# Two-layer Mamba-and-experts block on eight cores: the head of the first scan, with rows 0 to 3 of B spread by TensorE

## The diff under test

- Of unit 0, rows 0 to 3 of B no longer come from memory. TensorE spreads each by one matmul with a column of the identity, broadcast, as weights; VectorE copies two rows at a time from PSUM to `bb`. The store of B's rows remains, and rows 4 to 7, 8 to 11 and 12 to 15 are fetched one group after the other.
- The softplus of the three first dt blocks goes interleaved (Abs, Exp and Ln of three blocks in turn), and the first exp(A dt) stand behind it.
- ScalarE loads its silu table behind the rsqrt of the first norm; all six first taps stand ahead of the silus; dbc is copied out of PSUM by VectorE.
- The scaling of the z half of `w_in` stands behind the last convolution block, and the product of the z bias behind the transposes of C.
- Step -1 has its own order (`FIRST_ORDER`) and its own banks; the turns are new for all engines. The dynamic DMA scratch is 1024 in place of 2048.

```diff
@@ -61,9 +61,15 @@
 
 ORDER = ("Y3 Y4 Y5 DT3 DT4 O0 DT5 GN0 MU0 VAR0 O1 O2 M1.0 M1.1 Z0 Z1 XM0 XM1 M1.2 M1.3 Z2 Z3 XM2 XM3 M1.4 M1.5 Z4 Z5 XM4 XM5 W0 W1 XP0 CT0 M1.6 M1.7 W2 W3 Y0 M1.8 M1.9 Y1 W4 W5 M1.10 M1.11 Y2 M2.0 DT0 M2.1 DT1 M2.2 DT2")
 
+FIRST_ORDER = ("GN0 MU0 VAR0 XM0 XM1 XM2 XM3 XM4 XM5 SL0 XP0 DT0 DT1 BB0 DT2 BB1 SP0 BC0 DU0 DU1 BC1 DU2 CT0")
+FIRST_BANK = {"MU0": 6, "VAR0": 7, "XM0": 3, "XM1": 4, "XM2": 5, "XM3": 6, "XM4": 0, "XM5": 3, "XP0": 7,
+              "DT0": 6, "DT1": 7, "DT2": 5, "BB0": 0, "BB1": 1, "CT0": 6}
+FIRST_ROWS = ((0, 2), (2, 4))
+FIRST_LOGS = (5, 7, 8)
+
 AHEAD = 3
 
-WEAVE = {'pe': '11111111111111111111111111111111111111111111110000100 ...'
+WEAVE = {'pe': '11111111111111111111111111111111111111111111100100010 ...'
 
 
 def woven(name, operations, pieces):
@@ -715,6 +722,7 @@
             return (kind, name, int(i), event(int(i)))
 
         plan = [entry(word) for word in ORDER.split()]
+        first_plan = [("pre", word[:-1], int(word[-1]), None) for word in FIRST_ORDER.split()]
         order = [s for s in plan if s[1] != "GN"]
         NAC = 1 if SUMMED else 0
         NDB = len(psum) - NHT - NDA - NAC
@@ -752,6 +762,9 @@
                 kind, _, _, (event, at) = same[-1]
                 event.wait(eng, ALL[number[kind]], at)
                 return
+            if step == 0:
+                ((e_cc, 0), (e_dt, 1))[pos % NDB][0].wait(eng, ALL[0], (0, 1)[pos % NDB])
+                return
             same = [s for q, s in enumerate(order) if q % NDB == pos % NDB
                     and takes_part(s[1], number[s[0]] - 1)]
             if same:
@@ -765,10 +778,10 @@
             a, b = ROWS[q]
             if u.n:
                 e_v.wait(eng, ALL[u.n - 1], NS + b - 1)
-            if q == 0:
+            if q == (len(FIRST_ROWS) if u.n == 0 else 0):
                 e_bw.wait(eng, u)
-            if u.n == 0 and q >= 2:
-                e_bb[q - 2].wait(eng, u)
+            if u.n == 0 and q > len(FIRST_ROWS):
+                e_bb[q - 1].wait(eng, u)
             e_bb[q].inc_by(eng.dma_start(
                 bb[:, a:b, 0:u.T],
                 b_d[None, a:b, u.cols].to_broadcast([P, b - a, u.T])))
@@ -1242,11 +1255,14 @@
 
 
             def mu_stage():
+                mean = bank("MU", 0, v)[:, 0:v.T]
+
                 def pe(eng):
-                    bank_free(eng, units, "MU", 0)
+                    if v.n:
+                        bank_free(eng, units, "MU", 0)
                     for k in range(KC):
                         e_gn.wait(eng, v, k)
-                        ins = eng.matmul(bank("MU", 0)[:, 0:v.T], mean_w, xn[:, k, v.xcols],
+                        ins = eng.matmul(mean, mean_w, xn[:, k, v.xcols],
                                          start=(k == 0), stop=(k == KC - 1))
                         if k == KC - 1:
                             e_mu.inc_by(ins)
@@ -1308,17 +1326,48 @@
                 e_xc.inc_by(eng.activation(y, y, ACT.Silu), len(js))
 
 
+            def first_silu_stage():
+                def act(eng):
+                    for js in (range(0, 3), range(3, 5), range(5, KD)):
+                        silu_of(eng, js)
+                    exp_table(eng)
+                st[("SL", 0)] = {"act": act}
+
+
+            def first_rows_stage(i):
+                first, end = FIRST_ROWS[i]
+                out = bank("BB", i, v)[:, 0:(end - first) * v.T].rearrange(
+                    "p (n t) -> p n t", n=end - first)
+
+                def pe(eng):
+                    if i == 0:
+                        e_db.wait(eng, v)
+                    for n in range(first, end):
+                        row = ident[0:NX, RANK + n:RANK + n + 1].to_broadcast([NX, P])
+                        ins = eng.matmul(out[:, n - first, :], row, dbc[0:NX, 0:v.T],
+                                         start=True, stop=True)
+                        if n == end - 1:
+                            e_bm.inc_by(ins)
+                        yield
+
+                def dve(eng):
+                    e_bm.wait(eng, v, i)
+                    e_bb[i].inc_by(eng.tensor_copy(bb[:, first:end, 0:v.T], out))
+                st[("BB", i)], st[("BC", i)] = {"pe": pe}, {"dve": dve}
+
+
             def xm_stage(j):
-                out = da[j - 2] if v.n == 0 and j in (2, 3) else bank("XM", j)
+                out = bank("XM", j, v)
 
                 def pe(eng):
-                    if j == 0 and v.n == 0:
+                    if v.n:
+                        bank_free(eng, units, "XM", j)
+                    elif j == 0:
                         eng.wait_ge(s_scaled, 1)
-                    if v.n == 0 and j > 3:
-                        assert bank("XM", j) is bank("XM", j - 4)
-                        e_cv.wait(eng, v, 2 * (j - 4) + 1)
-                    elif not (v.n == 0 and j > 1):
-                        bank_free(eng, units, "XM", j)
+                    elif j == 3:
+                        e_ce.wait(eng, v)
+                    elif j == 5:
+                        e_cv.wait(eng, v, 1)
                     for k in range(KC):
                         if j == 0:
                             e_xh.wait(eng, v, k)
@@ -1331,46 +1380,39 @@
 
                 def act(eng):
                     if j == 0:
+                        e_op.wait(eng, v, back=2)
                         if v.n == 0:
                             eng.wait_ge(s_bias, CONV_READY - 1)
-                        e_op.wait(eng, v, back=2)
                     e_xm.wait(eng, v, j)
-                    ps, y = out, xc[:, v.par, j, 0:v.T]
                     if v.n == 0:
-                        eng.activation(ps[:, 0:2], before_0[:, j, :], ACT.Copy)
-                    e_xe.inc_by(eng.activation(y, ps[:, 2:2 + v.T], ACT.Identity,
-                                               scale=conv_w[:, j, 2:3], bias=conv_sb[:, j:j + 1]))
-                    if v.n == 0 and j in (3, 5):
-                        silu_of(eng, {3: range(0, 3), 5: range(3, 5)}[j])
+                        eng.activation(out[:, 0:2], before_0[:, j, :], ACT.Copy)
+                    e_xe.inc_by(eng.activation(xc[:, v.par, j, 0:v.T], out[:, 2:2 + v.T],
+                                               ACT.Identity, scale=conv_w[:, j, 2:3],
+                                               bias=conv_sb[:, j:j + 1]))
 
                 def dve(eng):
 
                     e_xe.wait(eng, v, j)
-                    ps, y, w = out, xc[:, v.par, j, 0:v.T], conv_w[:, j, :]
+                    y, w = xc[:, v.par, j, 0:v.T], conv_w[:, j, :]
                     for tap in range(2):
                         if tap:
                             e_cv.wait(eng, v, 2 * j)
                         e_cv.inc_by(eng.scalar_tensor_tensor(
-                            out=y, in0=ps[:, tap:tap + v.T], scalar=w[:, tap:tap + 1],
+                            out=y, in0=out[:, tap:tap + v.T], scalar=w[:, tap:tap + 1],
                             in1=y, op0=ALU.mult, op1=ALU.add))
                         yield
-
-                def silu(eng):
-                    silu_of(eng, range(KD - 1, KD) if v.n == 0 else range(KD))
-                    exp_table(eng)
-                st[("XM", j)] = ({"pe": pe, "act": act, "dve": dve}
-                                 | ({"act2": silu} if j == KD - 1 and (v.n == 0 or Z_WITH_CONV is None)
-                                    else {}))
+                st[("XM", j)] = {"pe": pe, "act": act, "dve": dve}
 
 
             def xp_stage():
                 def pe(eng):
                     if v.n == 0:
                         eng.wait_ge(s_big, 16 * 4)
-                    bank_free(eng, units, "XP", 0)
+                    else:
+                        bank_free(eng, units, "XP", 0)
                     for k in range(KD):
                         e_xc.wait(eng, v, k)
-                        ins = eng.matmul(bank("XP", 0)[0:NX, 0:v.T], w_xp[:, k, :],
+                        ins = eng.matmul(bank("XP", 0, v)[0:NX, 0:v.T], w_xp[:, k, :],
                                          xc[:, v.par, k, 0:v.T], start=(k == 0), stop=(k == KD - 1))
                         if k == KD - 1:
                             e_xp.inc_by(ins)
@@ -1382,22 +1424,28 @@
                     e_dp.wait(eng, v, back=1)
                     e_ct.wait(eng, v, back=1)
                     e_xp.wait(eng, v)
-                    e_db.inc_by(eng.activation(dbc[0:NX, 0:v.T], bank("XP", 0)[0:NX, 0:v.T],
+                    e_db.inc_by(eng.activation(dbc[0:NX, 0:v.T], bank("XP", 0, v)[0:NX, 0:v.T],
                                                ACT.Copy))
 
                 def sync(eng):
                     e_db.wait(eng, v)
                     e_bw.inc_by(eng.dma_start(b_d[:, v.cols], dbc[RANK:RANK + NS, 0:v.T]))
-                st[("XP", 0)] = ({"pe": pe, "act": act,
-                                     "sync": sync})
+
+                def dve(eng):
+                    e_xp.wait(eng, v)
```

(107 more changed lines are left out.)

6 lines of the change are left out of this document (4 added, 2 removed).

## The computation

```python
x = x + L0(_gn(x))                      # x: (8, 384, 32, 32) float32, 1024 tokens an image
# L0:
t = (t - mu) * rsqrt(var + 1e-05) * ln_w + ln_b
xm, z = split(t @ in_proj_w.T)          # 768 channels each
xc = silu(causal_conv(xm, 3 taps) + conv_b)
dbc = xc @ x_proj_w.T                   # 24 + 16 + 16 rows
dt, Bm, Cm = split(dbc, [24, 40])
dt = softplus(dt @ dt_proj_w.T + dt_proj_b)
dA = exp(dt * A);  dBu = (dt * xc) * Bm # 16 states for each of 768 channels
h = dA_t * h + dBu_t;  y_t = sum_n h * C_t        # over all tokens
y = (y + xc * D) * silu(z)
t = gelu(y @ out_proj_w.T @ mlp_w1.T + mlp_b1) @ mlp_w2.T + mlp_b2
x = x + L1(_gn(x))                      # 4 experts, 2 of them weighted per token
```

## Baseline

| | us |
|---|---|
| time, median of 3 runs | 624.98 (621.05 to 640.19) |
| profiled execution, its own time | 618.76 |
| its span, slowest core (core 1) | 616.7 |
| spans of the eight cores | 608.7 to 616.7 |
| busy in the span: PE, DVE, ACT, POOL | 517.4, 476.4, 404.6, 326.3 |

### Its profile

One profiled execution on the slowest core, in us unless ns is written; L12 is line 12 of the kernel. 1 busy time (PEld: TensorE's weight loads), 2 busy tenths in 40 slices (PEclk: granted clock), 3 DMA queues, 4 the chain that ended last, 5 costly groups with the idle time before them and its releaser, 6 DMA issues. The chain is left out here.

```text
span 616.7 us, 7653 instructions; the slowest of 8 cores (608.7 to 616.7 us)
## 1 busy us (share of the span) xinstructions
PE 517.4 (84%) x2431; PEld 375.4 (61%) x2431; DVE 476.4 (77%) x726; ACT 404.6 (66%) x768; POOL 326.3 (53%) x211
## 2 busy tenths in 40 slices
PE   3896789955778889789689867988799989999995
PEld 2774565633656555568465545555579968878784
DVE  3454998888899997989999999999642584795831
ACT  0376989996687888996676978855163565433530
POOL 0005577799798876888889899699400000000000
PEclk9995999995699999999879998999799999999999
DMA  6708500422300000155520101110279100100001
GB/s 157 239 10 72 57 0 2 80 51 66 115 0 27 26 28 2 30 108 160 76 102 1 52 26 33 45 52 26 75 247 322 54 1 1 69 2 36 17 0 57
DMA packets 19270, 38.88 MB, mean 63 GB/s; under 512 B 3005, under 2 KB 11517, under 8 KB 18838
## 3 DMA queue, kind: packets, MB, share of 16 engines
q1 hardware_dynamic: 16800, 29.06, 19.8%
q10 hardware_dynamic: 2422, 9.25, 4.6%
HBM read 36.65 MB, written 1.65 MB: 62 GB/s over the span
## 5 line engine op out<-in xcount | busy, mean ns | idle before, releaser
L806 POOL TENSOR_TENSOR vv<-big,bb 128x1152 f32<-128x1152 f32 (+1 forms) x95 | 223.9, 2364 | 6.2 <-DMA bb<-b_rows 4.1
L914 DVE TENSOR_TENSOR_SCAN hh<-bank,hl,vv 128x384 f32<-128x384 f32 x192 | 188.8, 1004 | 9.0 <-ACT bank L875 6.4
L875 ACT ACTIVATE bank<-big,a_neg 128x384 f32<-128x384 f32 (+2 forms) x288 | 149.7, 540 | 51.3 <-DVE hh L914 51.0
L1005 PE MATMUL bank<-ident,hh 128*128 128x128 f32 x768 | 131.6, 294 | 51.4 <-DVE hh L914 45.2
L1005 PEld LDWEIGHTS bank<-ident,hh 128*128 128x128 f32 x768 | 95.5, 149 | 110.0 <-DVE hh L914 65.3
L983 DVE SCALAR_TENSOR_TENSOR yy<-bank,ct,yy 128x384 f32<-128x384 f32 x162 | 97.3, 602 | 13.8 <-PE bank L1005 13.7
L970 POOL TENSOR_TENSOR yy<-yy,big 128x384 f32<-128x384 f32 x60 | 60.1, 1001 | 41.1 <-ACT big L957 41.1
L914 DVE TENSOR_TENSOR_SCAN hh<-bank,vv 128x512 f32<-128x512 f32 x48 | 57.6, 1212 | 1.9 <-POOL vv L806 1.2
L1182 PE MATMUL bank<-big,wring 128*128 128x256 f32 (+1 forms) x144 | 46.1, 447 | 2.3 <-DVE xc L1353 1.1
L957 ACT ACTIVATE big<-bank,ct 128x384 f32<-128x384 f32 x76 | 42.9, 565 | 5.1 <-PE bank L1005 5.1
L1211 PE MATMUL bank<-hid,wring 128*128 128x256 f32 (+1 forms) x144 | 44.5, 446 | 1.0 <-DMA wring<-in_w_m 0.6
(11 more groups left out here) (208 smaller groups left out, 863.8 us busy)
## 6 DMA issues: line engine op xcount, KB each, us to landing
wring<-in_w_m SPq DMA_DIRECT2D x24, 384.0 KB, 3.5
bb<-b_rows SPq DMA_DIRECT2D x6, 768.0 KB, 7.9
w_raw<-in_w_m SPq DMA_DIRECT2D x12, 384.0 KB, 6.6
big<-in_w_in ACTq DMA_DIRECT2D x2, 1152.0 KB, 10.2
big<-in_w1e ACTq DMA_DIRECT2D x1, 2304.0 KB, 15.9
big<-in_w2e ACTq DMA_DIRECT2D x1, 2304.0 KB, 21.9
bb<-b_rows SPq DMA_DIRECT2D x3, 512.0 KB, 11.5
xn<-in_x SPq DMA_DIRECT2D x3, 384.0 KB, 9.4
```

The source lines that it names most:

```text
L806: product = eng.tensor_tensor(vs_of(u, G3 * k, G3), wu[:, js, 0:u.T], bb[:, n:n + 1, 0:u.T].to_broadcast([P, G3, u.T]), ALU.mult)
L875: e_da.inc_by(eng.activation(da_of(u, t)[:, whole:], dt[:, j, whole:u.T], ACT.Exp, scale=a_neg[:, j, n:n + 1]))
L914: e_scan.inc_by(eng.tensor_tensor_scan(hh[:, ht0:ht0 + width], da[scan_no(u, t) % NDA][:, 0:width], vv[:, vt0:vt0 + width], first, ALU.mul ...
L1005: ins = eng.transpose(ht_of(key)[:, i * P:(i + 1) * P], hh_of(u, G3 * k + i, 1)[:, 0, c * P:(c + 1) * P], ident[:, :])
```

## A guess before measuring

It took VectorE, ScalarE and GpSimd as nearly full (42.96, 44.32 and 43.42 of 50 us busy). Winning 6 to 8 us at the scans and losing 1 to 2 gave 618.5 us from 624.98, 8 times in 10 between 611 and 625.

## Measured

New time over old: 1.0231, so slower.

| kernel | median us | ratio |
|---|---|---|
| before (beside the changed one) | 624.98 first, 632.59 over 4 runs (621.05 to 647.6) | 1 |
| changed | 634.88 over 4 runs (633.3 to 635.7) | 1.0231 (1.0177 to 1.0286) |

The changed kernel is slower by about 14 us. The profiled execution took 635.7 us, with spans of 619.9 to 633.9 us (before: 608.7 to 616.7).

A forecast was written before the change was run, and what follows sets the result against it.

The forecast's parts named there:

- The strongest way to a longer time: Long scan phase: 0.1 us more waiting in each of 96 slots costs 9.6 us, about 628.5 us; over 2% slower: 0.04.
- six earlier: Head of the kernel: the first scan starts near 46 us in place of 52.24 us.
- dbc 1 us sooner: Ahead of the first scan: one 1.28 us table load leaves the chain, so dbc comes about 1 us sooner.
- the last dt*x at 45.8 us: Ahead of the first scan: last dt*x ready at about 45.8 us, before 46.62, despite about 1.5 us of added VectorE copies.
- The second scan held by the bias product: Second scan: waits for z's bias product, 5.50 us of PE, starting near 44 us and ending near 49.5 us.
- the 8 us: GpSimd's products of state 4: start some 8 us earlier than 60.45 us, with rows 4 to 7 landed by then.
- The shift carries to the end: Whole scan phase: engines have hardly any slack, so the earlier start lasts, less 1 to 2 us lost again.
- the forecast of 6 us won: Whole kernel: 6 to 8 us won at the scans, 1 to 2 us lost, about 6 us net off 624.98 us.

## Looking back

### Why the prediction was wrong

The prediction was 618.5 us, 6 us faster, from an earlier first scan. The measured time is 634.9 us, 1.0231 of before.

**The main cause, missed altogether.** The new list of SyncE's turns, which the diff shows only as a string of digits, puts two broadcast fetches of B's rows for the last unit (576 and 768 KB) in one burst at 287.6 us, ahead of a 384 KB chunk of MLP weights issued at 293.9 us. The chunk lands after 13.4 us; TensorE idles 8.9 us for it, and scans 138 to 144 take 21.6 us in place of 9.8, so 11.8 us are lost. With SyncE's old list put back in the changed kernel it took 621.3 us (1.0065 of before, interval 1.0024 to 1.0106), and the chunk landed in 5.4 us, behind one fetch; the median core took 616.6 us in place of 627.0, 10.4 of the 14.5 us lost (612.5 with the kernel before). With the chunk moved ahead of one 768 KB fetch, and nothing else changed, it landed in 3.8 us and the median span of the cores was 614.3 us. In the kernel before, SyncE's new list alone gave 1.0186 (1.0071 to 1.03). This rests on both directions, put in and taken out.

By the Trainium skill's page DMA: Bandwidth & Descriptors, section Queues, rings and completion order, each DMA engine consumes the descriptors of one issuing engine's queue in ring order. The two landings, 13.4 us behind both fetches and 3.8 us ahead of the larger one, agree. So do the cores: in the three kernels that have this burst the chunk landed 0.9 to 3.5 us behind the second fetch on all 24 cores, whether that fetch took 8.6 us or 19.1.

**"The strongest way to a longer time is that the new turns fit the long scan phase worse."** The kind of cause was named, its size was spread evenly (0.1 us in each of 96 slots) and it got 4 per cent. In the runs most of it is one wait at one place. The lists were priced as if they could only shade the order, though the DMA queue's list decides which transfers stand behind which.

**The first scan "six earlier".** The term was mis-sized: 2.4 us earlier on the median core (48.5 to 46.1 us), 4.15 us between the two cores of the profile pages. The price was taken from core 1, the one with the longest span. In the kernel before the first row of B was back before the last dt*x on four cores, and 1.7 to 3.2 us behind it on the other four, core 1 among them. On the median core the change brought GpSimd's first product 0.8 us forward (44.4 to 43.6 us). Most of the earlier scan goes with the order: with the old chain and the new turns it starts at 45.6 and 46.3 us in two kernels, where VectorE has no dt blocks of the second group ahead of it (in the kernel before, two stand between 50.7 and 52.2 us on core 1). The four kernels with the new chain start at 44.6 to 46.1 us, so the chain, B's rows by TensorE and all, brought about 1 us beyond that.

**dbc 1 us sooner, and the last dt*x at 45.8 us.** The opposite came: the last dt*x was ready at 48.07 us on core 2, and on the median core 2.5 us later than before. From the start of the dbc copy to it, every core took 5.9 us before and takes 7.8 us now. Of these 1.9 us, 1.7 lie ahead of VectorE's first dt block, which comes 4.36 us behind the start of the dbc copy in place of 2.66, since in the interleaved softplus ScalarE's Ln for it stands behind the Abs of the third block, for whose product ScalarE waits 1.0 us; from there on VectorE works without a pause, with its second copy of B's rows (0.68 us) ahead of the third block. No run shows dbc sooner: it is copied at 36.8 to 38.3 us from the first transfer on the median core of the four kernels with the new chain, and at 37.0 to 37.7 us with the old one. The 0.5 us between the two profile pages are a difference of cores.

**The second scan held by the bias product.** The mechanism was right, the size was off: on core 2 the product ran 6.72 us in place of 5.50, at a mean granted clock of 0.58 in place of 0.72, began 1.5 us later than said, and the second scan started at 52.39 us and not at 49.5. On the median core the lead went from 2.4 us at the first scan to 1.9 us at the second. GpSimd's products of state 4 followed its other products without a wait for rows, so that step held in kind, and on core 2 none of its products up to 80 us waited for rows; of the 8 us there were 3.8 on the median core (56.0 to 52.2 us).

**"The shift carries to the end."** It was gone by scan 24 (104.2 us before, 106.4 after). From scan 12 to 48 the changed kernel takes 85.3 us in place of 79.3, and so does each of five kernels with the new turns of ScalarE, VectorE, TensorE and GpSimd, with either chain (85.0 to 85.6 us). One wait of 4.5 us in it was found, where ScalarE's silu with its table loads meets the start of the second group; that the silu causes it is read from the order of the trace and was not tested. These turns give 3.4 us back behind scan 144, and with the old chain and SyncE's old list they are neutral in the sum: 612.4 us on the median core, 612.5 before. Even where all turns are the same the lead does not last: with SyncE's old list and the other turns new, the new chain is 1.3 us ahead of the old one at the first scan, 0.4 us at scan 138 and 0.9 us behind at the last.

**What the chain is worth.** The chain, the new work ahead of the first scan, costs 2 to 6 us where the turns behind it are the same. Median span of the cores, us:

| turns from the first step with scans on | old chain | new chain |
|---|---|---|
| all old | 612.5 | 618.6 |
| SyncE's old, the others new | 612.4 | 616.6 |
| SyncE's new, the others old | 622.3 | not run |
| all new | 624.7 | 627.0 |

The 612.4 us were measured beside a kernel before with 613.9 us, not 612.5. All four kernels with the new chain need 179.8 to 181.7 us behind the last scan, all four with the old one 176.5 to 178.2. These 2 to 5 us, in code that the change did not touch, are not explained: the new DMA scratch size goes with the chain in all of them and was not tried alone. So the forecast of 6 us won fails in its own term too, and not by SyncE's list alone.

### What to carry to other kernels

Where a change brings a new static order along, compare the order of the transfers in the issuing queue with the old one, line by line, and ask of each small urgent load which large ones now stand ahead of it: here one exchange of two neighbours was worth 12.7 us, over twice the gain that was hoped for from the change itself. Price a wait for memory on all cores and not on the one of the page: here the same row was back in time on four cores, and 1.7 to 3.2 us late on four. Follow an early gain by the start times of a repeated instruction over the whole run: it shows where the lead is lost, and that there are several places.

### What the runs showed of the hardware that was not expected

- A 384 KB load of weights landed in 3.8 us with one 576 KB broadcast fetch issued 6.4 us ahead of it in the same queue, in 5.4 us with one of 768 KB, and in 13.4 us with both. Two fetches of 768 KB issued within 0.9 us behind it did not hold it up in the case of 3.8 us.
- The same row of B (128 KB, fetched to 128 partitions) took 3.6 to 7.2 us from issue to landing on the eight cores of one execution.
- A product of 36 matmuls of 128x128 by one column (float32) took 4.08 us at a granted clock of 1.00, 5.50 at 0.72, 6.72 at 0.58 and 7.68 at 0.50, the lower of the clock's two levels.
- With the kernel before's chain and all new turns, one core of eight escaped the weight wait and had a span of 607.2 us where another had 632.3, though all eight run the same list: on the one the second fetch of the burst landed in 8.6 us and TensorE had no wait, on the other it took 18.0 us and the wait was 10.4 us. The time is that of the slowest core.
